# Opening the expert passes half a product early, loading pass numbers in thirds, and swapping the last two turns in a two-times routed mixture-of-experts kernel

## The chip, the cores and the metric

The kernel runs on one core of one Trainium2 chip. The metric is device time in microseconds (us) of one launch, median of several runs. All arithmetic is float32 but for a few bfloat16 tables; all engines (TensorE, here PE; VectorE, DVE; ScalarE, ACT; GpSimd, POOL; SyncE, SP) are programmed by hand, with semaphores written out.

## What is computed

A block of 2048 tokens by 128 features goes through a mixture of experts, an attention-like layer, and the same mixture of experts again:

```python
x = x + 0.5 * ffn(layernorm(x))
x = x + attn(layernorm(x))
x = x + 0.5 * ffn(layernorm(x))
...
logits = xf @ gate_w.T + gate_b
top1 = jnp.argmax(logits, axis=-1)
for e in range(n_experts):
    h = jax.nn.relu(xf @ w1[e].T + b1[e])
    y = h @ w2[e].T + b2[e]
    out = out + jnp.where((top1 == e)[:, None], y, jnp.zeros((), y.dtype))
```

There are 8 experts with a hidden width of 512. The attention layer (a convolution, cosines and sines of projected values, running sums over time, a normalisation, a gate and an output projection) is the same in both versions and stands between the two.

## The kernel before

**Routing and passes.** Each of the two mixture-of-experts stages (f = 0 and f = 1) sorts the tokens by expert instead of computing all experts for all tokens. Sixteen blocks of 128 sorted tokens with up to 7 cuts between experts make 23 passes (`NPASS`); a pass is one block with one expert. `norm` or `normalise_group` makes the normed rows `xn`; `turn(q)` transposes four tiles of them on PE and `to_free(q)`, on ACT or DVE, copies the result to `xT`; `logits` multiplies by the gate weights; `route` on DVE finds each token's expert, rank and slot, with two short products on PE between (`ranks`, then `slot_tokens`, sixteen small matmuls over the masks `in_slot` that DVE makes in two halves). It writes `tok_i`, which token stands in which slot, and then the pass tables `exp_i` and `blk_i`: expert and block of each of the 23 passes. `keep_warm(n)` issues n matmuls of 512 columns whose result nobody reads. It stands in PE's instruction stream wherever PE would wait.

**What `passes(f)` does on each engine.** POOL issues 16 indirect gathers, block by block, from the HBM array `pairs` to `rows`, and later 16 scatters of the results. PE does, for block b, `turn_x(b)` (one transpose of the gathered block to `p_x` or `p_t`; it waits for the gather's landing); for pass i, `hidden(i, b)` (four matmuls of 128 by 128, `p_a` or `p_b`) and `expert_out(i, e)` (four matmuls that add up in `p_y` or `p_m`). ACT copies the turned block to `xsT` (`copy_x`) and the pass's weights with its biases, 644 columns, out of `w1_sb` to one of three places of `w1_now` (`copy_w1`). DVE does four `relu` instructions on the hidden product, adds the bias (`add_bias`, L1259) and then the product (`add_out`, L1267). In the profile a float32 matmul of 128 columns shows as two records, so that "x8" is one `hidden` or `expert_out`. Below, t5 is the turn of block 5, h4 the `hidden` of pass 4, out4 its `expert_out`.

**Dynamic numbers.** The tables' values become register values through `numbers(engine, table, i, top)`: one TENSOR_LOAD (L310) of `FEW` = 8 numbers, or of the last 7, on the queue of that engine, in order with everything else there. For PE, two loads stand ahead of the passes, one behind h0, and one behind each of out0, out1 and out2. ACT loads all three parts of `exp_i` in a row before its first copy. Each `expert_out` matmul and each `hidden` takes such a register in its address, computed by one more queue instruction (listed as ISA).

**Order on PE.** t0, t1, h0, then for each pass i: turn of block i + 2, `hidden` of pass i + 1, `expert_out` of pass i. The first `expert_out` comes behind a wait for `w2`. SP issues the weight loads: half of w1, then the stores of the normed rows, the other half of w1, w2 (2 MB), the second biases b2 (512 KB), and, once block 3's gather has landed (L365), `conv_w` (512 KB).

**Last turns.** In the second routing the groups of four tiles come in pairs. For the last pair, group 2 is normed by ACT (L565) and group 3 by DVE (L1170). PE turns group 2 first, then group 3 (L1114, L1115), and their logits follow in this order.

## Time and profile before

| | |
|---|---|
| median of 3 runs | 250.64 us (250.47 to 251.08) |
| the profiled execution, its own time | 251.46 us |
| its span | 249.3 us |
| mean granted clock of TensorE, share of full | 0.947 |
| busy in the span: PE, DVE, ACT, POOL | 217.1, 200.2, 124.7, 128.5 us |
| first passes (h0 to the last result) | about 29 to 74 us |
| second passes | about 195 to 242 us |

Times in the rows are from the start of the span. The profiled execution took 2.2 us more than its span, and 0.8 us more than the median run. "PE" rows are matmuls, whose ends are modelled; "PEld" rows are the weight loads ahead of them, and show best when PE goes on. The span has four parts: normalisation and first routing to about 28 us, first passes to 74, attention to 172, second routing and second passes from there on. The page's slices of granted clock show it at its full level but for stretches near the start, around 80 us, around 185 us and at the end.

### The profile page before, as it was taken

How to read it: one execution, taken by the hardware profiler on the slowest of the kernel's cores; microseconds unless marked ns; L12 is line 12 of the kernel's file. 1: busy time of each engine (PE TensorE's matmuls, PEld its weight loads, DVE VectorE, ACT ScalarE, POOL GpSimd, SP SyncE). 2: the span in 40 equal slices, each digit the busy share in tenths (PEclk: the TensorE clock that was granted, in tenths of full speed). 3: DMA queues.
4: the chain of work that ended last, by engine and by line, in shares of the span. 5: the costliest groups of instructions: out<-in, count | busy, mean ns of one | idle time of the engine just before them, and what ended most of it. 6: DMA issues, size and time to landing. Idle time of an engine off the chain costs nothing.

```text
span 249.3 us, 4357 instructions
## 1 busy us (share of the span) xinstructions
PE 217.1 (87%) x1327; PEld 147.1 (59%) x1327; DVE 200.2 (80%) x567; ACT 124.7 (50%) x192; POOL 128.5 (52%) x145
## 2 busy tenths in 40 slices
PE   3959699999980989999999999999869899999940
PEld 1514489999970354334334354457624799999930
DVE  3958688999988958998999989978586589999840
ACT  0710334544423276999999799635300534454200
POOL 8373777345552003276989988005003776355550
PEclk9997999999996599999999999999958999999995
DMA  7999463111113300000000000013510333001110
GB/s 187 328 341 408 128 186 98 59 45 33 34 43 109 82 3 0 0 0 0 0 3 0 0 1 0 4 42 101 149 47 21 107 108 99 31 32 34 43 42 0
DMA packets 19365, 18.36 MB, mean 74 GB/s; under 512 B 2960, under 2 KB 16528, under 8 KB 19216
## 3 DMA queue, kind: packets, MB, share of 16 engines
q1 hardware_dynamic: 13232, 10.50, 13.1%
q0 software_dynamic: 2560, 6.30, 8.2%
q10 hardware_dynamic: 3552, 1.31, 2.1%
q8 instruction: 11, 0.18, 0.3%
q14 instruction: 10, 0.08, 0.1%
HBM read 11.80 MB, written 6.29 MB: 73 GB/s over the span
## 4 chain that ended last, share of the span: by engine, by line
PE 74%; DVE 8%; issue 5%; DMA 5%; ACT 2%; POOL 2%; ACTq 1%; POOLq 0%; DVEq 0%
PE p_b L812 8%; PE p_a L886 8%; PE p_b L886 7%; PE p_y L895 7%; PE p_m L895 6%; PE p_y L1003 6%; PE p_x L1003 6%; PE p_b L942 5%; PE p_a L935 3%; POOL out_x L448 2%; PE p_c L955 2%; PE p_m L977 2%; PE p_m L969 2%; PE p_d L935 1%; DMA xr<-x_rows 1%
## 5 line engine op out<-in xcount | busy, mean ns | idle before, releaser
L632 ACT COPY w_now<-w_sb 128x644 f32 x46 | 33.4, 731 | 25.1 <-DVE rows L1259 12.6
L812 PE MATMUL p_b<-ones_b 128*128 128x512 bf16 x101 | 31.2, 474 | 11.2 <-DMA xr<-x_rows 7.1
L442 POOL DMA_INDIRECT rows<-pairs,tok_i x32 | 32.4, 1014 | 15.2 <-issue 9.1
L1250 DVE TENSOR_SCALAR hT<-p_a,w_now 128x128 f32<-128x128 f32 x96 | 27.0, 344 | 8.8 <-PE p_a L886 8.3
L812 PEld LDWEIGHTS p_b<-ones_b 128*128 128x128 bf16 x101 | 11.4, 118 | 27.3 <-issue 14.3
L895 PE MATMUL p_y<-w_sb,hT 128*128 x192 | 25.7, 277 | 0.9 <-DVE hT L1250 0.9
L886 PE MATMUL p_a<-imb,w_now 128*128 x192 | 25.9, 278 | 0.1
L1250 DVE TENSOR_SCALAR hT<-p_b,w_now 128x128 f32<-128x128 f32 x88 | 24.8, 344 | 0.9
L895 PEld LDWEIGHTS p_y<-w_sb,hT 128*128 128x128 f32 x192 | 23.3, 192 | 1.4 <-issue 1.3
L448 POOL DMA_INDIRECT out_x<-rows,tok_i x16 | 15.8, 985 | 15.7 <-DVE rows L1267 15.4
L886 PEld LDWEIGHTS p_a<-imb,w_now 128*128 128x128 f32 x192 | 23.3, 192 | 0.8 <-issue 0.5
L448 POOL DMA_INDIRECT x_rows<-rows,tok_i x16 | 15.7, 984 | 15.5 <-DVE rows L1267 15.2
L886 PE MATMUL p_b<-imb,w_now 128*128 x176 | 23.6, 277 | 0.0
L895 PE MATMUL p_m<-w_sb,hT 128*128 x176 | 23.3, 276 | 0.0
L886 PEld LDWEIGHTS p_b<-imb,w_now 128*128 128x128 f32 x176 | 21.4, 192 | 0.3
L895 PEld LDWEIGHTS p_m<-w_sb,hT 128*128 128x128 f32 x176 | 21.4, 192 | 0.0
L479 POOL TENSOR_TENSOR imb<-rows,w_now 128x2048 f32<-128x2048 f32 x4 | 18.6, 4642 | 2.6 <-DVE cs L1372 1.6
L468 POOL TENSOR_SCALAR ga<-val,dmix 128x512 f32<-128x512 f32 x4 | 4.1, 1022 | 25.2 <-ACT val L654 25.2
L1259 DVE SCALAR_TENSOR_TENSOR rows<-w_now,maskh,rows 128x128 f32 x46 | 15.8, 344 | 0.0
L1003 PE MATMUL p_x<-num,wbd_sb 128*128 128x512 f32 x32 | 15.6, 611 | 0.0
L1407 DVE TENSOR_TENSOR_SCAN num<-imb,num,p_t 128x512 f32<-128x512 f32 x12 | 14.4, 1261 | 1.1 <-POOL imb L479 1.1
L1003 PE MATMUL p_y<-num,wbd_sb 128*128 128x512 f32 x32 | 15.1, 604 | 0.0
(250 smaller groups left out, 409.7 us busy)
## 6 DMA issues: line engine op xcount, KB each, us to landing
pairs<-xr SPq DMA_DIRECT2D x8, 256.0 KB, 3.7
w_sb<-in_w SPq DMA_DIRECT2D x2, 1024.0 KB, 7.6
pairs<-xn SPq DMA_DIRECT2D x8, 256.0 KB, 4.5
w_sb<-in_w SPq DMA_DIRECT2D x1, 2048.0 KB, 10.3
xr<-in_x SPq DMA_DIRECT2D x2, 256.0 KB, 3.9
xr<-in_x ACTq DMA_DIRECT2D x2, 256.0 KB, 4.4
w_sb<-in_b SPq DMA_DIRECT2D x1, 512.0 KB, 11.3
rows<-pairs,tok_i POOLq DMA_INDIRECT x32, 2.8
```

Of the source, the lines that this page charges most:

```text
L442: g_.indirect_dma_start(out=rows[:, b, :, :].rearrange("p i d -> p (i d)"), out_offset=None, in_=pairs[:, :], in_offset=bass.IndirectOffse ...
L448: g_.indirect_dma_start(out=dst[:, :], out_offset=bass.IndirectOffsetOnAxis(ap=tok_i[:, b:b + 1], axis=0), in_=rows[:, b, 1, :], in_offset ...
L479: return g_.tensor_tensor(dst, src, g_of(c).rearrange("p (a m) -> p a m", a=1).broadcast_to(list(dst.shape)), ALU.mult)
L632: nc.scalar.copy(w1_now[:, i % 3, :], w1_sb[:, bass.ds(e, 1), :].rearrange("p a h -> p (a h)")).then_inc(w1_ready, 1)
L812: mm(p_b[:, :], ones_b[:, :], ones, start=True, stop=True)
L886: last = mm(p_h[i % 2][:, P * j:P * (j + 1)], w1_now[:, i % 3, P * j:P * (j + 1)], xsT[:, bass.ds(b, 1), :].rearrange("p a n -> p (a n)"), ...
L895: last = mm(p_ys[i % 2][:, 0:P], hT[:, i % 2, P * j:P * (j + 1)], w2_sb[:, bass.ds(e, 1), j, :].rearrange("p a d -> p (a d)"), start=(j == ...
L942: last = mm(p_b[:, :], cw_sb[:, j, D:2 * D], xT[:, CH * c + j:CH * c + j + CH], start=(j == 0), stop=(j == CK - 1))
L1003: return mm(p_hd[c % 2][:, :], wbd_sb[:, i, :, :].rearrange("p k h -> p (k h)"), num[:, i, :], start=(i == 0), stop=(i == 2 * M - 1))
L1250: last = ts(hT[:, i % 2, P * j:P * (j + 1)], p_h[i % 2][:, P * j:P * (j + 1)], w1_now[:, i % 3, HID + j:HID + j + 1], 0.0, ALU.add, ALU.max)
L1259: stt(x, w1_now[:, i % 3, HID + HC:WID], maskh[:, i:i + 1], x, ALU.mult, ALU.add).then_inc(xb_ready, 1)
L1407: v.tensor_tensor_scan(num[:, M + m, :], imb[:, m, :], unread[:, :], num[:, M + m, CH - 1:CH] if c else 0.0, ALU.add, ALU.bypass).then_inc ...
```

## The change

1. PE, both passes: `hidden` gets a `parts` argument, and h0 is split: its first two matmuls stand ahead of t1, the other two behind it. h1 then stands ahead of t2, and the turns of blocks 2 and 3 ahead of out0 and out1. From pass 2 on the order is as before.
2. PE, numbers: the second part of `blk_i` is loaded ahead of t0. The last three loads go behind out2 (eight numbers), out4 (seven) and out6 (seven), instead of out0, out1 and out2.
3. ACT, both passes: one third of the numbers is loaded ahead of the first copy, the second behind `copy_x(0)`, the last behind `copy_x(2)`; `copy_w1(1)` goes ahead of `copy_x(0)`, and `copy_w1(2)` ahead of `copy_x(2)`.
4. SP: the second biases are issued ahead of w2.
5. `keep_warm` goes from 10 to 8 ahead of `slot_tokens` in both routings, and behind it from 16 to 24 in the first and from 20 to 18 in the second.
6. The last two turns and their logits are swapped: group 3, normed by DVE, comes first; the two `to_free` waits follow.

```diff
--- before.py
+++ after.py
@@ -360,8 +360,8 @@
             for g in range(NG):
                 store_xn(0, g)
             sp.dma_start(w1_sb[:, E // 2:E, 0:HID], w1[:, E // 2:E, :]).then_inc(s_w1, 16)
+            sp.dma_start(w1_sb[:, :, HID + HC:WID], b2.rearrange("a (e d) -> a e d", e=E).broadcast_to([P, E, D])).then_inc(s_b, 16)
             sp.dma_start(w2_sb[:, :, :, :], w2).then_inc(s_w2, 16)
-            sp.dma_start(w1_sb[:, :, HID + HC:WID], b2.rearrange("a (e d) -> a e d", e=E).broadcast_to([P, E, D])).then_inc(s_b, 16)
             sp.wait_ge(s_rows[NG - 1], 16)
             sp.dma_start(cw_sb[:, :, :].rearrange("p a b -> p (a b)"), conv_w.broadcast_to([P, CK * 2 * D])).then_inc(s_cw, 16)
             sp.wait_ge(s_scat, 16 * NT)
@@ -568,7 +568,7 @@
             def to_free(q):
 
                 g = q % NG
-                act.wait_ge(xt_done, q + 1)
+                act.wait_ge(xt_done, q + 2 if q == 3 * NG - 2 else q + 1)
                 nc.scalar.copy(xT[:, PAD + CH * g:PAD + CH * (g + 1)], p_turned(q)[:, :]).then_inc(xT_ready, 1)
 
             def tokens_in_block(f):
@@ -632,19 +632,24 @@
                     nc.scalar.copy(w1_now[:, i % 3, :], w1_sb[:, bass.ds(e, 1), :].rearrange("p a h -> p (a h)")).then_inc(w1_ready, 1)
 
                 act.wait_ge(ids_ready, f + 1)
-                es = [e for i in range(0, NPASS, FEW) for e in numbers(mybir.EngineType.Activation, exp_i, i, E - 1)]
+                es = numbers(mybir.EngineType.Activation, exp_i, 0, E - 1)
                 if f == 0:
                     act.wait_ge(s_w1, 32)
                     act.wait_ge(s_b, 16)
                     act.wait_ge(b1_ready, 1)
                 act.wait_ge(tok_ready, f + 1)
-                for i in range(NPASS):
-                    if i < 2:
-                        copy_w1(i, es[i])
+                copy_w1(0, es[0])
+                copy_w1(1, es[1])
+                copy_x(0)
+                es += numbers(mybir.EngineType.Activation, exp_i, FEW, E - 1)
+                copy_x(1)
+                copy_w1(2, es[2])
+                copy_x(2)
+                es += numbers(mybir.EngineType.Activation, exp_i, 2 * FEW, E - 1)
+                for i in range(3, NPASS):
                     if i < NT:
                         copy_x(i)
-                    if i >= 2:
-                        copy_w1(i, es[i])
+                    copy_w1(i, es[i])
 
             def values(c):
                 act.wait_ge(zv_done, c + 1)
@@ -879,13 +884,14 @@
                     pe.wait_ge(s_rows[b], 16 * (f + 1))
                     nc.tensor.transpose(p_xs[b % 2][:, 0:P], rows[:, b, 0, :], ident[:, :]).then_inc(tx_done, 1)
 
-                def hidden(i, b):
+                def hidden(i, b, parts=range(HC)):
                     pe.wait_ge(xsT_ready, x0 + min(i, NT - 1) + 1)
                     pe.wait_ge(w1_ready, p0 + i + 1)
-                    for j in range(HC):
+                    for j in parts:
                         last = mm(p_h[i % 2][:, P * j:P * (j + 1)], w1_now[:, i % 3, P * j:P * (j + 1)],
                                   xsT[:, bass.ds(b, 1), :].rearrange("p a n -> p (a n)"), start=True, stop=True)
-                    last.then_inc(h_done, 1)
+                    if HC - 1 in parts:
+                        last.then_inc(h_done, 1)
 
                 def expert_out(i, e):
                     pe.wait_ge(hT_ready, p0 + i + 1)
@@ -900,22 +906,29 @@
                 pe.wait_ge(ids_ready, f + 1)
                 bs = numbers(mybir.EngineType.PE, blk_i, 0, NT - 1)
                 es = numbers(mybir.EngineType.PE, exp_i, 0, E - 1)
+                bs += numbers(mybir.EngineType.PE, blk_i, FEW, NT - 1)
                 turn_x(0)
+                hidden(0, bs[0], (0, 1))
                 turn_x(1)
-                hidden(0, bs[0])
-                bs += numbers(mybir.EngineType.PE, blk_i, FEW, NT - 1)
+                hidden(0, bs[0], (2, 3))
+                hidden(1, bs[1])
                 pe.wait_ge(s_w2, 16)
-                for i in range(NPASS):
+                turn_x(2)
+                expert_out(0, es[0])
+                hidden(2, bs[2])
+                turn_x(3)
+                expert_out(1, es[1])
+                for i in range(2, NPASS):
                     if i + 2 < NT:
                         turn_x(i + 2)
                     if i + 1 < NPASS:
                         hidden(i + 1, bs[i + 1])
                     expert_out(i, es[i])
-                    if i == 0:
+                    if i == 2:
                         es += numbers(mybir.EngineType.PE, exp_i, FEW, E - 1)
-                    if i == 1:
+                    if i == 4:
                         bs += numbers(mybir.EngineType.PE, blk_i, 2 * FEW, NT - 1)
-                    if i == 2:
+                    if i == 6:
                         es += numbers(mybir.EngineType.PE, exp_i, 2 * FEW, E - 1)
 
             def scores():
@@ -1042,9 +1055,9 @@
                 turn(q)
             all_logits()
             ranks(0)
-            keep_warm(10)
+            keep_warm(8)
             slot_tokens(0)
-            keep_warm(16)
+            keep_warm(24)
             passes(0)
             pe.wait_ge(s_x1[0], 16)
             keep_warm(20)
@@ -1111,14 +1124,14 @@
             logits(2 * NG)
             logits(2 * NG + 1)
             keep_warm(5)
+            turn(3 * NG - 1)
             turn(3 * NG - 2)
-            turn(3 * NG - 1)
+            logits(3 * NG - 1)
             logits(3 * NG - 2)
-            logits(3 * NG - 1)
             ranks(1)
-            keep_warm(10)
+            keep_warm(8)
             slot_tokens(1)
-            keep_warm(20)
+            keep_warm(18)
             passes(1)
 
         @block.vector
@@ -1454,7 +1467,7 @@
             def to_free(q):
 
                 g = q % NG
-                dve.wait_ge(xt_done, q + 1)
+                dve.wait_ge(xt_done, q if q == 3 * NG - 1 else q + 1)
                 v.tensor_copy(xT[:, PAD + CH * g:PAD + CH * (g + 1)], p_turned(q)[:, :]).then_inc(xTv_ready, 1)
 
             norm(0)
```

The opening of the passes in PE's queue (`xn`, `rows`, `imb` are the normed tiles, the gathered blocks and the place of `xsT`; `w_now` is `w1_now`), before:

```order
L812 MATMUL p_b<-ones_b 128x512 x16
L310 TENSOR_LOAD blk_i
L310 TENSOR_LOAD exp_i
L880 MATMUL p_x<-ident,rows 128x128
L880 MATMUL p_t<-ident,rows 128x128
L886 ISA
L886 MATMUL p_a<-imb,w_now 128x128 x4
L310 TENSOR_LOAD blk_i
L880 MATMUL p_x<-ident,rows 128x128
L886 ISA
L886 MATMUL p_b<-imb,w_now 128x128 x4
```

and now:

```order
L817 MATMUL p_b<-ones_b 128x512 x24
L310 TENSOR_LOAD blk_i
L310 TENSOR_LOAD exp_i
L310 TENSOR_LOAD blk_i
L885 MATMUL p_x<-ident,rows 128x128
L891 ISA
L891 MATMUL p_a<-imb,w_now 128x128 x2
L885 MATMUL p_t<-ident,rows 128x128
L891 MATMUL p_a<-imb,w_now 128x128 x2
L891 ISA
L891 MATMUL p_b<-imb,w_now 128x128 x4
L885 MATMUL p_x<-ident,rows 128x128
```

The second load of block numbers has moved ahead of all turns, two matmuls of the first product ahead of t1, and the second product ahead of t2.

The place behind out4 in PE's queue, in the change (before, no load stands here):

```order
L901 MATMUL p_y<-w_sb,hT 128x128
L310 TENSOR_LOAD blk_i
L885 MATMUL p_t<-ident,rows 128x128
L891 ISA
L891 MATMUL p_a<-imb,w_now 128x128 x4
```

The same stands behind out6, with `exp_i` for `blk_i`: two loads of seven numbers are now between a pass's output and the turn and product that follow it.

The last turns of the second routing in PE's queue, before:

```order
L812 MATMUL p_b<-ones_b 128x512 x5
L822 MATMUL p_t<-ident,xn 128x128 x4
L822 MATMUL p_b<-ident,xn 128x128 x4
L844 MATMUL p_a<-gw_sb,xT 128x8 x8
L862 MATMUL p_m<-oh,since 128x128
```

and now:

```order
L817 MATMUL p_b<-ones_b 128x512 x5
L827 MATMUL p_b<-ident,xn 128x128 x4
L827 MATMUL p_t<-ident,xn 128x128 x4
L849 MATMUL p_a<-gw_sb,xT 128x8 x8
L867 MATMUL p_m<-oh,since 128x128
```

`p_b` holds group 3, `p_t` group 2; the eight logits matmuls take group 3 first now.

## Rows read from the trace of the kernel before

**Rows 1.** The page, chain that ended last: shares of the span by engine.
```profile
PE 74%; DVE 8%; issue 5%; DMA 5%; ACT 2%; POOL 2%; ACTq 1%; POOLq 0%; DVEq 0%
```

**Rows 2.** Timeline of the first passes in mid-course: start, duration, engine, line, instruction, count.
```profile
38.51 1.13 DVE L1250 TENSOR_SCALAR hT<-p_a,w_now 128x128 f32<-128x128 f32 x4 [0.53 <-PE p_a L886]
...
40.10 0.97 PEld L895 LDWEIGHTS p_y<-w_sb,hT 128*128 128x128 f32 x8
...
41.10 0.97 PEld L886 LDWEIGHTS p_a<-imb,w_now 128*128 128x128 f32 x8
```

**Rows 3.** Timeline of the opening of the second passes; in brackets the engine's idle time before.
```profile
193.19 0.14 PEld L880 LDWEIGHTS p_x<-ident,rows 128*128 128x128 f32 x1 [0.46 <-DMA rows<-pairs,tok_i]
...
193.56 0.27 ACT L627 COPY imb<-p_x 128x128 f32<-128x128 f32 x1
193.72 0.73 ACT L632 COPY w_now<-w_sb 128x644 f32 x1
...
194.51 0.14 PEld L880 LDWEIGHTS p_t<-ident,rows 128*128 128x128 f32 x1 [1.18 <-DMA rows<-pairs,tok_i]
...
194.71 0.97 PEld L886 LDWEIGHTS p_a<-imb,w_now 128*128 128x128 f32 x8
...
195.91 1.13 DVE L1250 TENSOR_SCALAR hT<-p_a,w_now 128x128 f32<-128x128 f32 x4 [3.83 <-PE p_a L886]
...
197.17 0.97 PEld L895 LDWEIGHTS p_y<-w_sb,hT 128*128 128x128 f32 x8
...
200.47 0.97 PEld L886 LDWEIGHTS p_b<-imb,w_now 128*128 128x128 f32 x8
...
201.36 0.97 PEld L895 LDWEIGHTS p_y<-w_sb,hT 128*128 128x128 f32 x8
...
202.82 0.97 PEld L886 LDWEIGHTS p_a<-imb,w_now 128*128 128x128 f32 x8 [0.27 <-issue]
```

**Rows 4.** Instructions of line L310 near 32.1 and near 201.3: ns, then first start.
```profile
L310 PEldq TENSOR_LOAD <-exp_i x1: 588/588/588, 32.2 to 32.2; - x1
...
L310 PEldq TENSOR_LOAD <-exp_i x1: 1061/1061/1061, 201.3 to 201.3; - x1
```

**Rows 5.** Timeline of the opening of the first passes.
```profile
22.97 3.61 PE L812 MATMUL p_b<-ones_b 128*128 128x512 bf16 x16
...
27.65 0.14 PEld L880 LDWEIGHTS p_x<-ident,rows 128*128 128x128 f32 x1 [1.57 <-DMA rows<-pairs,tok_i]
...
36.99 0.14 PEld L880 LDWEIGHTS p_t<-ident,rows 128*128 128x128 f32 x1 [0.18 <-DMA rows<-pairs,tok_i]
...
37.32 0.97 PEld L886 LDWEIGHTS p_a<-imb,w_now 128*128 128x128 f32 x8 [0.19 <-issue]
```

**Rows 6.** The page, DMA issues: count, median us to landing.
```profile
rows<-pairs,tok_i POOLq DMA_INDIRECT x32, 2.8
```

**Rows 7.** Line L442 alone, the gather of block 5, first passes, issued at 31.4.
```profile
DMA to landing us min/median/max: 5.6/5.6/5.6
```

**Rows 8.** Windows, PE alone: stretch, PE busy (records), granted clock, DMA share, GB/s.
```profile
18.00:21.50 3.50, 3.50 (x11) 0.51 1.09 434
```

**Rows 9.** Timeline of the last turns and logits of the second routing.
```profile
176.29 1.11 DVE L1170 TENSOR_SCALAR xn<-xr,ln 128x128 f32<-128x128 f32 x4
...
178.47 0.59 ACT L572 COPY xT<-p_t 128x512 f32<-128x512 f32 x1 [0.42 <-PE p_t L822]
...
178.91 0.69 DVE L1458 COPY xT<-p_b 128x512 f32<-128x512 f32 x1 [1.51 <-PE p_b L822]
...
179.11 1.95 PE L844 MATMUL p_a<-gw_sb,xT 128*128 128x8 f32 x16 [0.24 <-ACT xT L572]
...
181.10 0.37 DVE L1198 TENSOR_TENSOR lg<-p_a,gb_sb 128x128 f32<-128x128 f32 x1 [1.50 <-PE p_a L844]
```

**Rows 10.** Timeline of the slot masks and slot products of the second routing.
```profile
186.20 1.73 DVE L1217 TENSOR_TENSOR w_now<-slot_s,slot_no 128x1024 bf16<-128x1024 bf16 x2
...
187.76 1.15 PE L871 MATMUL p_c<-val,w_now 128*128 128x32 bf16 x16
```

## The prediction, written before the changed kernel was run

> **What bounds the kernel now.** I read the chain that ended last first: 74% of the span is PE's own work [rows 1], so the question at each edit is whether PE waits there, and for whom. Then the timeline of the passes in mid-course [rows 2]: out4's weight loads start at 40.10, those of h6 at 41.10, 1.00 later with one turn between; out4 itself takes 0.89 of that. The `relu` whose result out4 takes ended at 38.51 + 1.13 = 39.64, 0.46 before out4 started. PE is the bound there, and by little: what delays its queue by over half a microsecond behind that `relu` shows in full, and nothing later gives it back, since each of the 23 passes takes PE's full time. Third, the opening of the second passes [rows 3], where PE does wait. t0 starts at 193.19 when block 0 has landed; t1 waits for block 1 until 194.51 with 1.18 idle before it, and h0, which needs only block 0, stands behind it and starts at 194.71. The reader should see that h0 waits for a block that it doesn't use. Fourth, the loads of numbers [rows 4]: eight numbers took 0.59 us, the last seven 1.06, and the queue does nothing else meanwhile. Last, the opening of the first passes [rows 5], where the fifth turn behind t0 is late for another reason than the first.
>
> **The change, second passes.** All in times of the profiled execution, and first without any earlier start of the gathers but for 0.2 that comes from the slot products (below). Block 1 lands so that t1 starts at 194.31. The second half of h0 follows 0.20 later, as h0 did [rows 3]. The whole h0 let `relu` start 1.20 after its first weight load (194.71 to 195.91); four of eight records fewer at 0.89 / 8 = 0.11 each leave 0.75, so `relu` starts at 195.26 and ends at 196.39. With the 0.13 from there to out0 (195.91 + 1.13 to 197.17), out0 starts at 196.52: 0.65 earlier. The first half of h0 is hidden in the wait for block 1, and h1 ahead of t2 fits too: it needs the copy of t1's result, 0.37 behind the turn and 0.27 long [rows 3], so it starts near 195.1 and is through by 196.1. h2 follows out0 by 1.00 at 197.5, now without a load of numbers before it; out1 comes at 198.5, behind t3 at 198.4. h3 then waits: copy 0.37 behind t3, weights 0.16 behind that, 0.73 long [rows 3], 0.15 to start: 199.8, where 199.4 would be PE's own pace. That wait is new, and costs 0.4 of what was won. Still h3 is 0.67 earlier than 200.47. out2 is at 200.7. Behind it stands a load of eight, 0.59 long; out2's `relu` result is there 0.9 before PE gets to out2, so I cost it at nothing, covered by out2's 0.89. h4 is at 201.7, 1.12 earlier than 202.82 [rows 3].
>
> **The loads of seven.** Before, one of them stood behind out2: it began at 201.3, as out2 did (201.36), and h4 started at 202.82 where 202.36 (out2 and 1.00) would have been free of it. Cost: 0.46. Now one stands behind out4 and one behind out6, in mid-course. PE's queue hands out4 over only when its `relu` is done, 0.46 before PE starts it [rows 2], and needs most of that for out4's own instructions. So the load begins with out4, as it did with out2; it ends 1.06 later and h6 starts 0.4 behind that, as h4 did behind 201.3 + 1.06, where 1.00 is PE's pace: I take 0.5 each. The lower bound is 0 (the load of seven behind out1 moved nothing that I can see), the upper is a load out in the open, 1.06. I take the value of the nearest row, since out2 is the like of out4. Two of them: 1.0. The second passes keep 1.12 - 1.0 = 0.12.
>
> **Slots and last turns, second routing.** DVE's four tiles are normed at 176.29 + 1.11 = 177.40 [rows 9]. Turned first, group 3 can be copied from 177.4 + 0.4 (turn to copy) = 177.8, and 0.69 later, at 178.5, it is ready; its logits need that and t of group 2 out of PE's way, about 178.65. They take half of 1.95, and then group 2's are ready too (178.47 + 0.59 = 179.06). The logits end 179.11 - 178.65 = 0.45 earlier, and with them all of `route`, whose first instruction starts at 181.10 when they are done. I take 0.43, bounds 0 and 0.5. The run of ten matmuls ahead of the slot products ends after the first masks are ready; of the 1.73 of masks the second part ends at 187.93, and the products at 188.91 [rows 10]. They can't end before 187.93 and half of their 1.15, which is 188.5: the gain is 0 to 0.4, I take 0.2, and it is in the walk above. The 18 warm matmuls behind end before the gather lands, as the 20 did. Second half in all: 0.12 + 0.43 = 0.55 earlier.
>
> **First passes.** The start gains nothing: 16 warm matmuls take 3.61 from 22.97 [rows 5], 24 take 5.41 and end near 28.4, where t0 started at 27.65. t0 is 0.7 late; the half product ahead of t1 makes up for most of it, and out0 comes within 0.2 of before. What decides is t5: it waited for its gather until 36.99 [rows 5], since that gather took 5.6 [rows 7] where the median is 2.8 [rows 6], beside the 512 KB of `conv_w`, which is still issued when block 3 lands. h4 follows t5 by 0.33. Anything won before is lost there; I give 0.07. Then the two loads of seven behind out4 and out6: 1.0. Before, this half's load behind out2 was covered by the same late gather. First half: 1.0 - 0.07 = 0.93 later.
>
> **The rest.** Biases ahead of w2: w2 is then last, but PE asks for it only behind h1, later than the end of both; the cover is the routing, and without it out0 would wait. ACT's loads in thirds: the first copies of weights had time, since h0 waited for t1; nothing. The part between 74 and 172 only shifts.
>
> **Sum.** 0.93 - 0.55 = 0.4 later: 251.9 for the profiled execution (251.46), which is 0.82 above the median of 250.64; against the median 250.64 + 0.4 = 251.0. By the Trainium skill, Runtime: NRT & Kernel Launch, section "Instruction fetch mechanics", a load costs about 200 ns for each register; a load of seven would be 1.4 and each exposed load 0.34 dearer, 1.4 over four: 252.4. The trace disagrees: eight took 0.59 and seven 1.06 [rows 4].
>
> **Rivals.**
> *Loads hidden.* If PE's queue is further ahead in mid-course than I think, the four loads of seven cost nothing. Then the first passes give 0.07 and the second 1.12 + 0.43: 1.6 faster, 249.0. For it: the load behind out1 cost next to nothing. Against: out2's 0.46, with the same order. Where half is hidden (0.25 each) it is 250.0, hardly outside my case. Chance of under 0.2 each: 0.2.
> *Loads in the open, slower.* Place: the queue behind out4 and out6, in both passes. If the turn behind the load and the product behind the turn are issued late as well (the 0.4 above is that already, once), and the next `relu` is then late for its own output, each costs up to 1.06 instead of 0.5: 2.2 more, 253.2; at 0.8 each, 1.2 more, 252.2. It decides from 0.6 each. The page's 200 ns a register would land here too. For it: nothing gives time back in mid-course. Against: PE has 0.89 of out4 to run meanwhile. Chance 0.2.
> *Late clock, slower too.* In the first routing the clock stood at half (0.51) for 18.0 to 21.5 [rows 8]. Should it rise 2 us later, some of the 24 warm matmuls take twice as long, and t0 comes a further 0.5 to 1 late: 251.7. Chance 0.07.
> *The gather of block 5 not late* in most executions: then 0.3 more of the opening survives, 250.7; part of my own case.
> *The change not doing what it says*: the new order stands in the queue, so hardly.
>
> **Numbers.** About 0.3% (0.75 us) is what a measurement here can tell from no change: 249.9 to 251.4. My case, 250.2 to 251.7, has 0.53, of which 0.43 is inside the bound and 0.1 above. The hidden loads have 0.2, all faster. The open loads 0.2 and the clock 0.07, nearly all above, 0.05 of them inside; that is 0.2 faster, 0.48 the same, 0.32 slower. The range has to reach into both rivals: 249.2 to 252.3 leaves out 0.08 below and 0.1 above.
>
> **What would show it.** In the profile after: h0 in two halves around t1, with PE idle before t1 only after four records; out0 of the second passes near 0.65 earlier relative to its first gather, h4 1.1; a hole of about 0.5 ahead of the turn and product behind out4 and out6 in both passes, and none behind out0 and out1; in the first passes t5 still waiting for its gather near 37; `route` starting 0.4 earlier after group 3's norm. I am wrong if the holes behind out4 and out6 are under 0.2 or over 0.8, if t5 of the first passes comes at 36.5 or sooner, or if the logits don't end earlier.

## The result and the profile after

The changed kernel took 253.56 us (median of 4 runs, 253.09 to 253.88); the kernel before, run beside it on the same chip, took 250.86 us (4 runs, 250.47 to 251.68). The ratio is 1.0078, with a 95% interval of 1.0048 to 1.0109. That is slower, and 1.3 us above the top of the range that was forecast. Twelve more runs of the changed kernel (e5 below) on another chip gave 253.13 us (251.52 to 254.07) against 251.78 us (24 runs, 250.63 to 254.02): 1.0039, 1.0007 to 1.0072. The direction stands in both; the size lies between 1.0 and 2.7 us, and single runs of one and the same kernel lie 3 us apart. Part of the reason belongs to the answer. The profiled execution of the changed kernel is the fastest of its four runs, 1.63 us over the one of the kernel before, with a span 2.0 longer; the traces can explain that much.

| | before | after |
|---|---|---|
| profiled execution, its own time | 251.46 us | 253.09 us |
| its span | 249.3 us | 251.4 us |
| PE busy | 217.1 us | 218.8 us |
| granted clock over the span | 0.947 | 0.939 |

The page of the changed kernel: the chain that ended last (by engine, then its first lines), and the group of the warm matmuls (count, then busy us and mean ns, then idle before).

```profile
PE 78%; DVE 8%; issue 4%; DMA 4%; POOL 2%; ACT 1%; POOLq 0%; DVEq 0%; ACTq 0%
PE p_b L817 11%; PE p_a L891 8%; PE p_b L891 8%; PE p_y L901 7%; PE p_m L901 6%; PE p_y L1016 6%; PE p_x L1016 5%; PE p_b L955 5%; PE p_a L948 3%; POOL out_x L448 2%; PE p_c L968 2%; PE p_m L982 2%; PE p_m L990 2%; PE p_a L849 1%; PE p_d L948 1%
...
L817 PE MATMUL p_b<-ones_b 128*128 128x512 bf16 x103 | 33.3, 492 | 11.3 <-DMA xr<-x_rows 7.1
```

PE has 78% of the chain where it had 74 [rows 1]. At its head, with 11% where they had 8 before, are the matmuls of L817 that `keep_warm` issues and nobody reads. Something waits for work that has no reader, and that can only be what stands behind it in PE's queue.

**First passes, opening** of the changed kernel, timeline (start, duration, engine, line, instruction, count; in brackets the engine's idle time before):

```profile
22.20 1.20 PE L876 MATMUL p_c<-val,w_now 128*128 128x32 bf16 x16 [2.13 <-DVE w_now L1230]
...
23.24 6.84 PE L817 MATMUL p_b<-ones_b 128*128 128x512 bf16 x24
...
29.71 0.14 PEld L885 LDWEIGHTS p_x<-ident,rows 128*128 128x128 f32 x1
...
30.63 0.52 PEld L891 LDWEIGHTS p_a<-imb,w_now 128*128 128x128 f32 x4 [0.78 <-issue]
...
31.07 0.14 PEld L885 LDWEIGHTS p_t<-ident,rows 128*128 128x128 f32 x1
31.18 0.53 PEld L891 LDWEIGHTS p_a<-imb,w_now 128*128 128x128 f32 x4
...
31.94 1.13 DVE L1263 TENSOR_SCALAR hT<-p_a,w_now 128x128 f32<-128x128 f32 x4 [3.63 <-PE p_a L891]
```

t0 stood at 27.65 with 1.57 of idle time before it that a gather ended [rows 5]. Now it stands at 29.71, right behind the warm matmuls, and no wait for a gather is left. The 24 took 6.84, not the 5.41 that 3.61 for 16 had made me expect. The windows say why (stretch, PE busy and records, granted clock, DMA share, GB/s):

```profile
20.20:22.20 2.00, 0.00 (x1) 1.00 1.15 435
22.90:26.40 3.50, 3.50 (x16) 0.51 0.75 316
26.40:28.34 1.94, 1.94 (x10) 1.00 0.34 91
```

The eight matmuls ahead of the slot products ran at 2.4 GHz and were done by 20.1. PE then idled 2.13. Right behind that the clock was at 1.2 GHz, for the first 3.4 us of the long run: a 512-column matmul starts every 0.427 us there, against 3.61 / 16 = 0.226 for each in the run of the kernel before. The half clock had stood at 18.0 to 21.5 in the kernel before [rows 8], when nothing that matters was waiting.

**Second passes, opening** (the last row ends with the window; all four `relu` take 1.13):

```profile
188.68 1.19 PE L876 MATMUL p_c<-val,w_now 128*128 128x32 bf16 x16 [0.37 <-DVE w_now L1230]
...
189.71 5.94 PE L817 MATMUL p_b<-ones_b 128*128 128x512 bf16 x18
...
195.27 0.14 PEld L885 LDWEIGHTS p_x<-ident,rows 128*128 128x128 f32 x1
196.63 0.14 PEld L885 LDWEIGHTS p_t<-ident,rows 128*128 128x128 f32 x1
197.50 0.61 DVE L1263 TENSOR_SCALAR hT<-p_a,w_now 128x128 f32<-128x128 f32 x2 [4.46 <-PE p_a L891]
```

The same again. Block 0 landed at 194.01; t0 came at 195.27, 1.26 later, since 18 warm matmuls took 5.94. The window 183.33 to 193.57 has a clock of 0.50; about half of the 18 ran in it. In the kernel before the clock was back at full speed by 188.7, and 20 of them took 4.48. What differs ahead of the run is that the eight leave PE idle for 0.37 before the slot products, where the ten left no such gap; e3 and e4 below bear on it.

**Where the time went.** The same instructions in both traces:

| point | before | after | later by |
|---|---|---|---|
| logits of the first routing (`lg`) | 15.65 | 15.85 | 0.20 |
| t0 of the first passes | 27.65 | 29.71 | 2.06 |
| last `relu` of the first passes ends | 72.90 | 74.91 | 2.01 |
| norm of the last tiles starts | 176.29 | 178.03 | 1.74 |
| logits of the second routing (`lg`) | 181.10 | 182.29 | 1.19 |
| t0 of the second passes | 193.19 | 195.27 | 2.08 |
| last `relu` of the second passes ends | 238.58 | 240.61 | 2.03 |

1.86 is lost between the first logits and t0, 0.55 is won in the last turns, and 0.89 is lost again between the second logits and t0. From t0 to the last `relu` each set of passes takes what it took, to 0.05, but that is two differences that cancel: from t0 to h4 it is 0.95 and 0.92 shorter (the new opening), from h4 on 0.92 and 0.87 longer (two loads of seven in each). Counted from `lg`, h4 starts at 22.57 and 21.69, where it started at 21.67 and 21.73. So by h4 the late t0 has eaten what the opening won, in the first passes 0.9 more, and behind h4 the loads show in full. In the stretch between (2.01 to 1.74) nothing was changed; 0.27 of its scatter is in the sum too.

**The last turns** of the changed kernel do what was forecast of them:

```profile
178.03 1.11 DVE L1183 TENSOR_SCALAR xn<-xr,ln 128x128 f32<-128x128 f32 x4
178.42 1.10 PE L827 MATMUL p_b<-ident,xn 128*128 128x128 f32 x4
179.56 0.69 DVE L1471 COPY xT<-p_b 128x512 f32<-128x512 f32 x1 [0.42 <-PE p_b L827]
180.21 0.59 ACT L572 COPY xT<-p_t 128x512 f32<-128x512 f32 x1 [0.42 <-PE p_t L827]
180.31 1.95 PE L849 MATMUL p_a<-gw_sb,xT 128*128 128x8 f32 x16
182.29 0.37 DVE L1211 TENSOR_TENSOR lg<-p_a,gb_sb 128x128 f32<-128x128 f32 x1 [2.04 <-PE p_a L849]
```

From the norm's start to `lg` it is 4.26; it was 4.81 [rows 9].

**Second passes, in course**, PE's weight loads: out2 is followed by the load of eight, out4 (206.77) and out6 (210.98) by the loads of seven (the last row ends with the window).

```profile
202.09 0.97 PEld L891 LDWEIGHTS p_b<-imb,w_now 128*128 128x128 f32 x8 [0.40 <-issue]
...
203.98 0.97 PEld L891 LDWEIGHTS p_a<-imb,w_now 128*128 128x128 f32 x8
...
205.88 0.97 PEld L891 LDWEIGHTS p_b<-imb,w_now 128*128 128x128 f32 x8
206.77 0.97 PEld L901 LDWEIGHTS p_y<-w_sb,hT 128*128 128x128 f32 x8
207.94 0.14 PEld L885 LDWEIGHTS p_t<-ident,rows 128*128 128x128 f32 x1 [0.20 <-issue]
208.20 0.97 PEld L891 LDWEIGHTS p_a<-imb,w_now 128*128 128x128 f32 x8
...
210.98 0.97 PEld L901 LDWEIGHTS p_y<-w_sb,hT 128*128 128x128 f32 x8
212.17 0.14 PEld L885 LDWEIGHTS p_t<-ident,rows 128*128 128x128 f32 x1 [0.21 <-issue]
212.42 0.41 PEld L891 LDWEIGHTS p_a<-imb,w_now 128*128 128x128 f32 x3
```

h3 (202.09) stands 0.40 idle, the new wait. h4 follows h3 by 1.89, so the load of eight costs nothing. h6 follows h5 by 2.32, where 1.89 is PE's pace: a hole of 0.43. Behind out6 it is the same: h8 comes 1.44 after out6 starts, where 1.00 is the pace, a hole of 0.44. The two loads themselves took 1.07 each.

### The profile page after: what moved, and what is told of

The parts are those of the page before. It is cut to its first block, busy times and chain, and to the rows that moved or that the text cites. A ratio compares the mean times of both kernels' runs of the same rounds, so it can differ in the third digit from the quotient of the medians.

```text
span 251.4 us, 4363 instructions
## 1 busy us (share of the span) xinstructions
PE 218.8 (87%) x1329; PEld 147.7 (59%) x1329; DVE 200.1 (80%) x567; ACT 124.6 (50%) x192; POOL 128.5 (51%) x145
## 4 chain that ended last, share of the span: by engine, by line
PE 78%; DVE 8%; issue 4%; DMA 4%; POOL 2%; ACT 1%; POOLq 0%; DVEq 0%; ACTq 0%
PE p_b L817 11%; PE p_a L891 8%; PE p_b L891 8%; PE p_y L901 7%; PE p_m L901 6%; PE p_y L1016 6%; PE p_x L1016 5%; PE p_b L955 5%; PE p_a L948 3%; POOL out_x L448 2%; PE p_c L968 2%; PE p_m L982 2%; PE p_m L990 2%; PE p_a L849 1%; PE p_d L948 1%
## 5 line engine op out<-in xcount | busy, mean ns | idle before, releaser
L817 PE MATMUL p_b<-ones_b 128*128 128x512 bf16 x103 | 33.3, 492 | 11.3 <-DMA xr<-x_rows 7.1
L442 POOL DMA_INDIRECT rows<-pairs,tok_i x32 | 32.6, 1019 | 15.0 <-issue 9.2
L1263 DVE TENSOR_SCALAR hT<-p_a,w_now 128x128 f32<-128x128 f32 x96 | 27.0, 344 | 10.9 <-PE p_a L891 10.5
L817 PEld LDWEIGHTS p_b<-ones_b 128*128 128x128 bf16 x103 | 12.2, 123 | 28.8 <-issue 16.5
L479 POOL TENSOR_TENSOR imb<-rows,w_now 128x2048 f32<-128x2048 f32 x4 | 18.5, 4636 | 2.6 <-DVE cs L1385 1.6
```

The lines of the kernel that those rows point to most:

```text
L442: g_.indirect_dma_start(out=rows[:, b, :, :].rearrange("p i d -> p (i d)"), out_offset=None, in_=pairs[:, :], in_offset=bass.IndirectOffse ...
L479: return g_.tensor_tensor(dst, src, g_of(c).rearrange("p (a m) -> p a m", a=1).broadcast_to(list(dst.shape)), ALU.mult)
L817: mm(p_b[:, :], ones_b[:, :], ones, start=True, stop=True)
L1263: last = ts(hT[:, i % 2, P * j:P * (j + 1)], p_h[i % 2][:, P * j:P * (j + 1)], w1_now[:, i % 3, HID + j:HID + j + 1], 0.0, ALU.add, ALU.max)
```

## The experiments

Two theories to begin with. *The counts*: the new numbers of warm matmuls are the loss, and the new order, the loads and the swap are worth about what was forecast. *The order*: the half product and the moved loads cost more than forecast. A third came up on the way: the places at which the clock falls differ from execution to execution, and what looks like an effect of an edit is the draw. In the table each row has the timed runs, the runs of the kernel before on the same chip (33 runs at 251.67 for e1 to e4, 24 at 251.78 for e5 to e8, 29 at 251.61 for e9 to e11, 17 at 251.93 for e12), and the ratio of the two.

| | edit | median, us (lowest to highest, runs) | ratio, 95% interval |
|---|---|---|---|
| e1 | change with the old counts | 251.01 (250.74 to 251.91, 11) | 0.9973 (0.9946 to 1.0000) |
| e2 | before with the new counts | 251.30 (251.02 to 253.48, 11) | 1.0010 (0.9979 to 1.0041) |
| e3 | change, old count ahead of the slots | 251.01 (250.59 to 252.92, 10) | 0.9985 (0.9951 to 1.0020) |
| e4 | change, old counts behind the slots | 251.95 (250.38 to 252.92, 10) | 0.9999 (0.9967 to 1.0031) |
| e5 | the change again | 253.13 (251.52 to 254.07, 12) | 1.0039 (1.0007 to 1.0072) |
| e6 | before with the last turns swapped | 250.96 (250.00 to 251.74, 12) | 0.9976 (0.9951 to 1.0000) |
| e7 | e1, loads of seven put into waits | 249.54 (249.20 to 250.68, 7) | 0.9917 (0.9882 to 0.9951) |
| e8 | before, one execution | 252.89 (1) | |
| e9 | e7 with the new counts | 251.64 (249.48 to 252.26, 12) | 0.9987 (0.9959 to 1.0015) |
| e10 | e7, six more behind the slots | 251.44 (249.26 to 252.42, 11) | 0.9978 (0.9949 to 1.0008) |
| e11 | e7, six fewer behind the slots | 251.80 (250.33 to 252.51, 11) | 1.0000 (0.9975 to 1.0026) |
| e12 | e7 again | 249.41 (249.26 to 251.44, 12) | 0.9915 (0.9885 to 0.9945) |

### The counts undone, and the counts alone

e1, in the changed kernel (ahead of and behind `slot_tokens(0)`, then `slot_tokens(1)`):

```diff
-            keep_warm(8)
+            keep_warm(10)
-            keep_warm(24)
+            keep_warm(16)
-            keep_warm(8)
+            keep_warm(10)
-            keep_warm(18)
+            keep_warm(20)
```

> The changed kernel with the four counts of warm matmuls as before (10 and 16, 10 and 20). Clock theory: the loss is in the warm runs; t0 goes back to the landing of block 0 in both halves (near 27.7 and 12.1 us after the first instruction of the second route), two loads of seven still cost 0.43 each in both passes, the logits still end about 0.5 earlier: 250.6 to 251.3 us. Rival, the new order of the passes and of the loads is what costs: stays at 253.0 to 253.6.

Measured: 251.01, where the full change took 253.13 to 253.56. The rest of the change isn't slower than before; with the counts of the change it is. The two were timed on different chips; by their ratios to the kernel before (0.9973 and 1.0039) the counts cost 1.7 us.

e2 is the same edit the other way round, on the kernel before (10, 16, 10, 20 become 8, 24, 8, 18).

> The kernel before with only the four counts changed (8 and 24, 8 and 18). Clock theory: the 24 take about 6.8 us, t0 is 2 us late in the first half and about 1 us in the second: 253.0 to 254.0 us. Rival: within 0.3 us of before.

Measured: 251.30, ratio 1.0010. In the median the counts alone cost nothing that shows, though three of the eleven runs took 253.2 to 253.5. This missed, and the miss is the most useful one here. The counts did to t0 what they do in the change. The second passes of e2, PE's weight loads:

```profile
194.19 0.14 PEld L880 LDWEIGHTS p_x<-ident,rows 128*128 128x128 f32 x1
194.44 0.14 PEld L880 LDWEIGHTS p_t<-ident,rows 128*128 128x128 f32 x1
195.11 0.97 PEld L886 LDWEIGHTS p_a<-imb,w_now 128*128 128x128 f32 x8 [0.54 <-issue]
```

t0 comes at 194.19, 1.0 later than at 193.19 [rows 3]. But t1, which follows only 0.25 behind, still makes block 1's landing, and h0 starts 0.40 later than before, not 1.0. In the old order a late t0 hides in the wait for block 1, which lands 1.3 behind block 0. In the changed order the copy of block 0 and half a product stand between t0 and t1: t1 came 1.36 after t0 in both passes of the changed kernel, and in none of the ten traces of the new order does it come sooner than 1.2 behind t0. At h4 this is plain. In the second passes h4 came 21.73 behind `lg` in the kernel before and 21.77 in e2; in the new order it came at 20.70 with t0 on time (e1) and at 21.69 and 21.80 with t0 late (the change, e5). **The product ahead of t1 uses the slack that had covered a late t0.** For the first passes this comparison is missing: in e2's execution the 24 ran at 2.4 GHz, and no trace shows the old order with a slow run of 24.

e3 and e4 undo one side each: e3 has `keep_warm(10)` ahead of the slot products and keeps 24 and 18 behind; e4 keeps 8 ahead and has 16 and 20 behind.

> The changed kernel with 10 warm matmuls ahead of the slot products again, but 24 and 18 behind. If the missing two ahead are what keeps the clock at half, the 24 take 5.4 us, t0 is 0.7 late, which the late gather of block 5 hides, and the time is 250.6 to 251.4. If it is the long run behind by itself, 252 or more.

> The changed kernel with 8 ahead, but 16 and 20 behind as before. Clock theory: still at half behind the slot products; 16 end near 28.3, 0.6 late and hidden by block 5's gather, 20 in the second half end 1.3 to 1.5 us behind block 0's landing: 251.8 to 252.6. If only the length of the run behind counts: 250.6 to 251.2.

Measured: 251.01 and 251.95, the one with runs in two clusters (250.6 to 251.2 and 252.1 to 252.9), the other spread over 2.5 us. Either half of the edit undone wins back one to two of the 2 us; the intervals overlap, so the medians don't settle which side weighs more. The traces do for the second routing. The two runs of warm matmuls and t0, first in e3 (ten ahead, 18 behind), then in e4 (eight ahead, 20 behind):

```profile
184.60 4.47 PE L817 MATMUL p_b<-ones_b 128*128 128x512 bf16 x10
189.85 4.08 PE L817 MATMUL p_b<-ones_b 128*128 128x512 bf16 x18
194.24 0.14 PEld L885 LDWEIGHTS p_x<-ident,rows 128*128 128x128 f32 x1 [0.80 <-DMA rows<-pairs,tok_i]
```

```profile
183.19 3.62 PE L817 MATMUL p_b<-ones_b 128*128 128x512 bf16 x8
188.21 6.28 PE L817 MATMUL p_b<-ones_b 128*128 128x512 bf16 x20
194.12 0.14 PEld L885 LDWEIGHTS p_x<-ident,rows 128*128 128x128 f32 x1
```

The clock fell 0.9 us behind `lg` in both. With ten ahead it was back at full 7.8 behind `lg`, the 18 took 4.08, and t0 waited for its gather. With eight ahead it was back only at 11.1, and the run behind held t0 1.5 us behind its gather. So in the second routing it is the two matmuls taken away ahead of the slot products that made the run behind slow; the table further down has the same split in the other traces.

### The same kernels again

e5 is the changed kernel with no edit, e8 the kernel before with none.

> The changed kernel itself, once more. The four runs of it so far were 253.1 to 253.9; the 33 runs of the kernel before in the last job spread over 250.6 to 253.6. If its loss is there whatever the times at which the clock falls and rises in a run, the median is again 253.2 to 253.8, all runs over 252.5. If those four runs only had them at bad places, the runs spread as the others do, from under 251.5 up, with a median of 251.5 to 252.8.

> The kernel before itself, one look. In the first profile the clock fell to half at 18.1 and 181.9 us and rose at 21.5 and 188.7. If these times are not fixed by the program but vary from run to run, they stand elsewhere here by up to 3 us, and the start of t0 in the second passes and the end of the 20 warm matmuls at about 88 us move with them; if the program fixes them, they stand within 0.2 us of the first.

e5 came out between its two cases: five runs at 251.5 to 252.4, seven at 253.1 to 254.1, the median 253.13. So the four runs of the result had fallen in the upper part, and the loss isn't 2.7 us in every execution. Its profiled execution (252.01) shows what differs; windows of the first routing, first the result's trace, then e5's, the same instructions in both kernels:

```profile
18.50:21.80 3.30, 1.57 (x8) 1.00 1.13 396
22.90:26.30 3.40, 3.40 (x16) 0.50 0.78 325
```

```profile
18.50:21.80 3.30, 2.91 (x8) 0.50 1.04 354
22.90:26.30 3.40, 3.40 (x21) 1.00 0.81 342
```

The half clock lies 4.4 us apart. In e5 it met the short run ahead of the slot products, which could afford it, and t0 came at 28.35. e8 shows that in the kernel before it moves as well: there it met the 16 warm matmuls (window 23.90 to 27.30, clock 0.50), where it had stood at 18.1 to 21.5. The place isn't set by the program alone; e8 was run to ask that. But e8's 252.89 can't be put down to the clock. Its t0 came at 28.70, 0.3 behind its gather, and t1 then waited for block 1, which took 3.7 us to land:

```profile
30.61 0.14 PEld L880 LDWEIGHTS p_t<-ident,rows 128*128 128x128 f32 x1 [1.76 <-DMA rows<-pairs,tok_i]
```

A further 0.70 of e8's 1.83 us of longer span was lost ahead of the first `lg`. So the executions differ by more than the clock's place.

### The swap alone

e6, on the kernel before:

```diff
-            turn(3 * NG - 2)
             turn(3 * NG - 1)
-            logits(3 * NG - 2)
+            turn(3 * NG - 2)
             logits(3 * NG - 1)
+            logits(3 * NG - 2)
```

with the two waits of `to_free` as in the change.

> The kernel before with only the last two turns, their logits and their copies swapped. By the trace of the changed kernel the logits end about 0.5 us earlier behind the norm of group 3: 0.3 to 0.6 us less than before. Rival, the gain is taken up by the run of warm matmuls behind the slot products, which then ends after block 0 has landed: 0 to 0.2 less.

Measured: 250.96, ratio 0.9976 (the interval reaches 1.0000) or 0.6 us, where 0.43 was forecast and the trace shows 0.55. e1 is this and the new opening with the moved loads; it has the same ratio. So the two together come to nothing that shows, and the traces of e1 and the kernel before say how: from `lg` to h4 e1 is 0.90 and 1.03 shorter, from h4 to the last `relu` 0.91 longer in both. What the new opening wins the loads of seven give back.

### The loads of seven taken off PE's path

e7 is e1 with the two loads of seven at places where PE waits, ahead of t0 and behind out1; the load of eight stays behind out2:

```diff
                 bs += numbers(mybir.EngineType.PE, blk_i, FEW, NT - 1)
+                bs += numbers(mybir.EngineType.PE, blk_i, 2 * FEW, NT - 1)
                 turn_x(0)
...
                 expert_out(1, es[1])
+                last_es = numbers(mybir.EngineType.PE, exp_i, 2 * FEW, E - 1)
...
                     if i == 2:
-                        es += numbers(mybir.EngineType.PE, exp_i, FEW, E - 1)
-                    if i == 4:
-                        bs += numbers(mybir.EngineType.PE, blk_i, 2 * FEW, NT - 1)
-                    if i == 6:
-                        es += numbers(mybir.EngineType.PE, exp_i, 2 * FEW, E - 1)
+                        es += numbers(mybir.EngineType.PE, exp_i, FEW, E - 1) + last_es
```

> The changed kernel with the old counts of warm matmuls, and PE's last three loads of numbers where the trace shows PE waiting: the seven block numbers ahead of t0, the seven expert numbers behind out1 (h3 waits there for its weights for 0.5 us), the eight behind out2. If the holes of 0.43 behind out4 and out6 are the loads' own cost, they go, in both passes: 1.7 us less than e1_old_warm (251.0), 249.2 to 249.6. Rival, PE makes up for such holes later or they only move: 250.6 to 251.0.

Measured: 249.54, 1.47 less than e1 (on another chip; by the two ratios 1.4). The holes are gone; e12, the same kernel, in the second passes (h5 to h8):

```profile
202.81 0.97 PEld L891 LDWEIGHTS p_b<-imb,w_now 128*128 128x128 f32 x8
...
204.71 0.97 PEld L891 LDWEIGHTS p_a<-imb,w_now 128*128 128x128 f32 x8
...
206.60 0.97 PEld L891 LDWEIGHTS p_b<-imb,w_now 128*128 128x128 f32 x8
...
208.50 0.97 PEld L891 LDWEIGHTS p_a<-imb,w_now 128*128 128x128 f32 x8
```

One product every 1.89 or 1.90, with no idle time. In e1 h6 came 2.38 and h8 2.32 after the product before, holes of 0.49 and 0.43. Four loads at 0.43 to 0.49 are 1.8; 1.4 to 1.5 came out. The price of a load of seven in mid-course was forecast at 0.5, and it is shown. The kernel beats both others.

The rest of the 1.8 is in the traces too: the load of seven ahead of t0 isn't free. In e7's second passes block 0 had landed at 193.3; the load ran from 192.7 for 1.07 us, and t0 stands right behind its end, though the view names the gather:

```profile
193.78 0.14 PEld L885 LDWEIGHTS p_x<-ident,rows 128*128 128x128 f32 x1 [0.86 <-DMA rows<-pairs,tok_i]
```

In e12 it is the same in both halves: t0 comes 12.48 behind `lg`, 0.02 behind the end of the load, where e1 has 12.14 and 12.11. From `lg` to the last `relu` e12 is 0.62 and 0.55 shorter than e1: 0.9 of holes less 0.3 of this. A better place for that load was not tried.

### The counts once more, on the best order

e9 has 8, 24, 8 and 18 as in the change; e10 has 22 and 26 behind the slot products in place of 16 and 20, e11 has 10 and 14; the rest is e7.

> e7_loads_in_waits with the changed kernel's counts of warm matmuls (8 and 24, 8 and 18). Put on the kernel before, these counts cost nothing (1.001), put on the changed one they cost 1.5 to 2 us. Theory: a late t0 is hidden in the old order, where h0 waits for block 1 (1.3 us behind block 0) anyway, and shows in full in the new one. Then this is 1.3 to 2.2 us over e7 (249.5): 250.8 to 251.7. Rival, the counts only met bad times of the clock in the runs of the changed kernel: 249.4 to 250.2.

> e7_loads_in_waits with 6 more warm matmuls behind the slot products in each half (22 and 26), 10 ahead. If the run behind is what t0 waits for once it is too long, the second half loses 6 x 0.226 less what was free (about 0.1 to 0.8): 0.6 to 1.3 us, and the first half 0.2 to 0.8 (16 matmuls ended 0 to 1.9 before block 0 landed): in all 250.3 to 251.6. Rival, PE's queue takes them while it would wait anyway: 249.4 to 249.8.

> e7_loads_in_waits with 6 fewer warm matmuls behind the slot products in each half (10 and 14). t0 is never late, but PE is idle 1.4 us longer before it. If that idle time lets the clock fall into the opening of the passes (in the look at e7 it fell at 29.4, and h0 and h1 ran at half), it costs 0.5 to 1.5 us in most executions: 249.8 to 251.0. Rival, the run behind the slots is needless: 249.2 to 249.6.

All three lie 1.9 to 2.3 us above e7. e9 repeats the step from e1 to the change (2.1 by medians, 1.8 and 1.7 by ratios). e10 shows that a long run behind the slots is enough by itself: its 26 in the second routing ran at 2.4 GHz, and t0 came 1.07 behind its gather. e11, 0.8 above its expectation, shows the other side: too short a run, and the clock falls where the passes begin. Its window 25.20 to 27.80 has an idle PE; behind it:

```profile
25.20:27.80 2.60, 0.04 (x1) 1.00 0.29 87
27.80:34.60 6.80, 6.11 (x27) 0.50 0.52 155
```

h0 to out0 ran there at 1.2 GHz, and a second such stretch met the opening of e11's second passes. The old counts don't rule this out: in e7's own execution (250.68) the clock fell at 29.4, and h0 and h1 of the first passes ran at half. By the Trainium skill, TensorE: Matmul & The Clock Gate, section "What's actually happening", an idle engine loses its clock and a busy one is granted it again, which is the reason for such runs at all; e11 agrees. Of a run that is itself slow and stands in the way, only the rows above speak.

> The kernel of e7 once more, nothing changed. Its lead (249.54, 0.9917 of before) rests on seven runs, while the same kernel with other counts of warm matmuls came to 251.4 to 251.8 in another job. If the counts are what made the difference, it comes again near 249.3 to 250.2, ratio 0.990 to 0.995. If it was the draw of the clock's phase in those seven runs, it comes to 250.8 to 251.8, ratio 0.997 to 1.000, and then the measured effects of e9, e10 and e11 against it fall too.

Measured: 249.41, ratio 0.9915, as e7. So the 2 us between it and e9, e10, e11 aren't the draw of seven runs. Within each kernel the draw remains: e12 has eight runs at 249.3 to 249.4 and four at 250.4 to 251.4; e10 reached 249.26 in its best run, and had 252.42 in its worst.

### One measure for all of them

From `lg` of a routing to the first `relu` of its passes, in each of the fourteen profiled executions, and where the clock stood at half, from and to, counted from the same `lg`; the rows of the changed kernel (first and second routing) and of e12 (second), as an example:

```profile
15.85 0.37 DVE L1207 TENSOR_TENSOR lg<-p_a,gb_sb 128x128 f32<-128x128 f32 x1 [2.47 <-PE p_a L861]
```

```profile
179.88 0.37 DVE L1209 TENSOR_TENSOR lg<-p_a,gb_sb 128x128 f32<-128x128 f32 x1 [2.04 <-PE p_a L849]
...
192.36 0.14 PEld L885 LDWEIGHTS p_x<-ident,rows 128*128 128x128 f32 x1 [0.86 <-DMA rows<-pairs,tok_i]
193.56 0.14 PEld L885 LDWEIGHTS p_t<-ident,rows 128*128 128x128 f32 x1
194.43 1.12 DVE L1261 TENSOR_SCALAR hT<-p_a,w_now 128x128 f32<-128x128 f32 x4 [3.58 <-PE p_a L891]
```

| kernel | first | second | both | that execution | half clock, first | second |
|---|---|---|---|---|---|---|
| before | 14.67 | 14.81 | 29.48 | 251.46 | 2.4 to 5.8 | 0.8 to 7.6 |
| before again (e8) | 15.65 | 14.81 | 30.46 | 252.89 | 7.5 to 10.9 | 1.2 to 8.1 |
| e6, before, turns swapped | 14.69 | 14.74 | 29.43 | 250.24 | 7.1 to 10.6 | 0.0 to 6.9 |
| e2, before, new counts | 14.85 | 15.02 | 29.87 | 251.30 | 2.6 to 6.0 | 0.9 to 11.1 |
| change | 16.09 | 15.21 | 31.30 | 253.09 | 7.1 to 10.5 | 1.0 to 11.3 |
| change again (e5) | 14.62 | 15.32 | 29.94 | 252.01 | 2.7 to 6.1 | 1.3 to 11.5 |
| e3, ten ahead, 24 and 18 | 15.97 | 14.24 | 30.21 | 252.11 | 3.4 to 10.2 | 0.9 to 7.8 |
| e4, eight ahead, 16 and 20 | 14.43 | 15.55 | 29.98 | 251.93 | 2.1 to 5.5 | 0.9 to 11.1 |
| e1, change, old counts | 14.21 | 14.22 | 28.43 | 250.75 | 2.4 to 5.8 | 1.3 to 8.1 |
| e7, loads in waits | 15.40 | 14.33 | 29.73 | 250.68 | 3.3 to 6.7, 13.5 to 16.9 | 1.5 to 4.9 |
| e12, loads in waits | 14.56 | 14.55 | 29.11 | 249.26 | 7.1 to 10.6 | 0.5 to 7.3 |
| e9, its new counts | 16.05 | 14.32 | 30.37 | 250.93 | 3.6 to 10.4 | 1.5 to 4.9 |
| e10, longer run | 15.87 | 15.04 | 30.91 | 252.42 | 7.5 to 10.9 | 1.8 to 5.2 |
| e11, shorter run | 15.78 | 15.26 | 31.04 | 251.80 | 2.1 to 5.5, 12.3 to 19.2 | 0.0 to 6.8, 13.6 to 17.0 |

The last two columns say how much is draw. In the first routing the half clock begins anywhere from 2.1 to 7.5 us behind `lg`, whatever the kernel, and a run of 22 or 24 that meets it (the change, e3, e9, e10) puts the first `relu` at 15.87 to 16.09; with 24 that run at full clock (e2, e5) it is on time, and 16 that meet it (e6, e12) lose nothing that shows. In the second routing it always begins 0 to 1.8 behind `lg`. Where it begins at 0.8 to 1.3, it ends at 7.6 to 8.1 in the four executions with ten matmuls ahead of the slot products and at 11.1 to 11.5 in the four with eight. (Where it begins at 1.5 or later, in e7, e9 and e10, it ends by 5.2 with either.) So the loss of the second half is not only the draw: it comes with the count ahead.

Where the run of warm matmuls doesn't hold t0, the new order needs 14.2 to 14.6 (e1, e12, the first of e4 and e5, the second of e3, e7 and e9), the old 14.7 to 14.9: the half product works, at 0.1 to 0.6 each. Where it does, the new order needs 15.0 to 16.1, and the old order with the new counts only 15.0. These are single executions; the second column compares like with like best, since e2, the change and e5 all have 18 matmuls there that took 5.9 to 6.0. Against its own order on time (14.81 and 14.22) that costs the old one 0.21 and the new one 1.0 to 1.1.

## Why the prediction was wrong

It forecast +0.4 us and no change, and it was +1.0 to +2.7, slower. By its own steps:

- **"24 take 5.41 and end near 28.4 … t0 is 0.7 late"** is the step that failed first. It took the price from 16 matmuls that had all run at full clock. The run started at 23.24, 0.27 later, and t0 came 6.47 behind that, 1.06 more. Everything from there on is late by it. Where the 24 run at full clock they don't hold t0 at all: in e5 it waited 0.38 for its gather, and came 0.5 later than before, counted from `lg`.
- **"The 18 warm matmuls behind end before the gather lands, as the 20 did"** is the second, and it had no price at all. They held t0 1.26 behind its gather. It isn't the 18 that failed: with ten ahead of the slot products (e3) they do end before the gather lands. The step that put taking two away ahead at nothing but an earlier slot product is the wrong one; with eight ahead the clock was at half for 3.4 us longer, and half of the 18 met it.
- **"The half product ahead of t1 makes up for most of it"**, with out0 within 0.2 of before: right for the lateness of 0.7 it was said of. In e5's first passes t0 is 0.5 later than before and out0 0.05 earlier, counted from `lg`. But it gives back 0.43 to 0.49 between t0 and out0 whatever the lateness, and no more: in the change t0 is 1.85 late and out0 1.42. What it leaves out is that the new order no longer has the wait for block 1 as cover, which in e2's second passes took a t0 late by 0.80 down to an h0 late by 0.21.
- **Late clock**, the rival, was the right mechanism with a chance of 0.07 and 0.7 us of price in the first half only. I looked at where the half clock stood in one execution, and took that place for a property of the program. In the first routing it moves by 4 to 5 us from one execution to the next, counted from `lg`, e8 against before, e5 against the result. A term for its meeting the other run was due in both halves: at 0.43 against 0.226 a matmul, the eight that fit into 3.4 us are 1.6 us longer, and the 18 of the second half, of which half ran at 1.2 GHz, held t0 1.26 too long.
- **Loads of seven**, 0.5 each: measured 0.43 and 0.44 in the second passes, 0.43 to 0.49 in e1, and 1.47 us for four by taking them away. The price is right. **The load of eight behind out2**: nothing, right. Both other rivals, loads hidden and loads in the open, are out.
- **h3's new wait** 0.4: there, 0.40 idle ahead of it. **t0 to out0 0.65 shorter, h4 1.12 earlier**: with t0 late the trace has 0.49 and 0.92 from t0 on, the 0.2 of the slots apart; with t0 on time, in e1, out0 comes 0.59 and h4 1.03 earlier behind `lg` than before. Right, but in the change itself the late t0 leaves 0.04 of the 1.12.
- **Last turns** 0.43, slots 0.2: measured 0.55 and, from `lg` to the end of the slot products, 7.58 against 7.81 [rows 9, 10], 0.23. Right.
- **"What decides is t5"**, and "anything won before is lost there": wrong. t5 came at 38.31 without a wait, 1.8 behind its landing, since all turns were late. But it doesn't decide on time either. Block 5 landed 21.3 after the first `lg` in the trace that I read, and 19.8 to 20.8 after it in the twelve others that show its landing; in e1 t5 stands at 36.53 with no idle time before it, at PE's own pace. The 5.6 us gather [rows 7] belonged to one execution. So the first half could keep what its opening won, which I had given away but for 0.07: in e1 h4 starts 20.77 behind the first `lg`, 0.90 earlier than before, and in e5, with the 24 at full clock, 0.56 earlier.
- **Biases ahead of w2, ACT's loads in thirds**: no row shows PE waiting for either. They weren't tried alone.

Put together: my steps sum to +0.4, with t0's 0.7 hidden by t5. e1, the change without the new counts, gave 0.9973, or 0.7 us faster. The traces put that gap of 1.1 almost whole into the first passes. There h4 was 0.90 earlier and not 0.07, since t5 doesn't bind and the 16 don't hold t0; the loads of seven took their 0.9; in all e1's first half is as long as before, where I had 0.93 more. Its second half with the last turns is 0.67 shorter, where I had 0.55. The loss of the full change against e1, 2.1 us by 253.13 and 251.01 and 1.7 by the ratios, is the two mis-sized runs.

What stays open: what share of the loss falls in each half in a typical execution (the two executions of the change show 1.4 and 0.4 more from `lg` to the first `relu` than before, then none and 0.5); what sets the place at which the clock falls in the first routing; how the old order does when its 24 run at half; and whether e7 gains from another place for the load ahead of t0, or from other counts.

## What to carry to other kernels

A warm-up run of a fixed count has two prices: read its time at the full and at the half clock, and see whether the longer one still ends before the thing behind it in the queue can start. Work that is pulled into a wait uses up that wait as cover; ask what else had been hidden in it. A run of them also acts on the next one: two fewer ahead of the slot products made half of the run behind them slow. And a load of numbers on the bound engine belongs where that engine waits anyhow, and only if it ends before the wait does: moving four of them was worth 1.4 to 1.5 us, twice what the change without its new counts had won, and 0.3 in each half was left lying because one of them outlasted the wait for block 0.

## What the runs showed of the hardware

- The stretches at 1.2 GHz in the two routings last from 3 to 10 us. In the first routing they begin at other times in other executions of the same instructions: near 18.1 and 23.9 in two of the kernel before, near 18.5 and 22.9 in two of the changed one. In the second they begin within 1.8 us behind `lg` in all fourteen.
- Where that stretch began 0.8 to 1.3 behind the second `lg`, it ended at 7.6 to 8.1 in the four executions with ten matmuls of 512 columns ahead of the slot products and at 11.1 to 11.5 in the four with eight.
- One execution says little about such a kernel: the kernel before ran from 250.5 to 254.0 us, and its median was 250.64 and 250.86 over three and four runs, 251.6 to 251.9 over 17 to 33. Part of that may be the chip, since the groups ran on different ones. Not all of it is the clock at the passes: the first `lg` stands at 15.5 to 16.5 in the fourteen traces, and the gather of block 5 landed 19.8 to 21.3 behind it.
- A load of seven numbers on PE's queue takes 1.06 to 1.08 us in all fourteen traces and one of eight 0.59 to 0.62, but for the first of each first routing, 0.78 to 0.79. In mid-course the one is exposed by 0.43 to 0.49, the other by nothing.
